# A graph layer with a routed feed-forward: top-two choice on raw logits, one-hots scaled on ScalarE, and the first slot's order

**Profile.** How to read it: one execution, slowest core, us unless ns; L and a number is a source line. 1 busy time by engine, 2 the same in 40 slices (tenths; PEclk the granted TensorE clock), 3 DMA queues, 4 the chain that set the end, 5 groups by cost and what they waited for, 6 DMA issues and landing times. The chain is left out here.

```text
span 1966.8 us, 32803 instructions
## 1 busy us (share of the span) xinstructions
PE 1523.4 (77%) x9094; PEld 1198.7 (61%) x9094; DVE 1437.6 (73%) x3110; ACT 1080.5 (55%) x2380; POOL 1218.8 (62%) x1151
## 2 busy tenths in 40 slices
PE   7748577776777767667777776644999999999997
PEld 5535455554544545445554554533889888989896
DVE  7777777877778777787777777898666666666664
ACT  5656666656666566666656663761443434343443
POOL 1277777777777777777777775102456565656553
PEclk9967877777777776877777767775999999999999
DMA  5554545445464454554546453287233333333322
GB/s 166 171 147 126 141 140 164 132 140 156 138 165 137 134 153 140 164 143 135 147 139 166 121 135 91 98 297 202 32 50 50 50 50 50 50 50 50 50 42 34
DMA packets 142715, 233.44 MB, mean 119 GB/s; under 512 B 31143, under 2 KB 107569, under 8 KB 141361
## 3 DMA queue, kind: packets, MB, share of 16 engines
q0 software_dynamic: 62848, 147.68, 31.5%
q1 hardware_dynamic: 69765, 81.13, 13.4%
q10 hardware_dynamic: 9932, 2.52, 0.7%
HBM read 188.94 MB, written 43.15 MB: 118 GB/s over the span
## 5 line engine op out<-in xcount | busy, mean ns | idle before, releaser
L1050 POOL DMA_INDIRECT gather_ring<-node_table,src_slot x880 | 843.7, 959 | 268.4 <-issue 260.6
L1143 PE MATMUL bank<-gather_ring,onehot 128*128 128x264 f32 x1760 | 660.0, 536 | 296.8 <-DVE acc L1068 293.7
L1143 PEld LDWEIGHTS bank<-gather_ring,onehot 128*128 128x128 f32 x1760 | 440.1, 265 | 466.3 <-DVE acc L1068 362.7
L1068 DVE TENSOR_TENSOR acc<-acc,bank 128x264 f32 x880 | 377.5, 429 | 168.9 <-DVE acc L1068 112.3
L1991 POOL DMA_INDIRECT out_rows<-y,token_idx x105 | 202.2, 1926 | 221.7 <-DMA out_rows<-y,token_idx 157.9
L1959 ACT ACTIVATE hid<-bank,cols 128x256 f32<-128x256 f32 (+1 forms) x448 | 209.8, 550 | 141.8 <-PE bank L1907 138.8
L1907 PE MATMUL bank<-xe,w_hi 128*128 128x256 f16 (+1 forms) x1792 | 284.6, 267 | 0.9 <-ACT hid L1959 0.5
L1924 PE MATMUL bank<-w,hid_hi 128*128 x1680 | 278.3, 273 | 0.1
L1164 ACT ACTIVATE onehot<-iota_free,neg_dst 128x128 f32<-128x128 f32 x880 | 267.3, 386 | 0.0
L1095 DVE TENSOR_TENSOR gather_ring<-gather_ring,bank 128x2048 f32<-128x2048 f32 x110 | 250.5, 2277 | 2.0 <-ACT bank L1181 2.0
L1181 ACT ACTIVATE bank<-zbuf 128x64 f32<-128x64 f32 x110 | 25.0, 228 | 401.0 <-DVE zbuf L1090 401.0
(11 more groups left out here) (284 smaller groups left out, 1765.5 us busy)
## 6 DMA issues: line engine op xcount, KB each, us to landing
w_stage<-in_L_ffn_W SPq DMA_DIRECT2D x16, 1024.0 KB, 6.9
gather_ring<-node_table,src_slot POOLq DMA_INDIRECT x880
dst_row<-dst_rows SPq DMA_DIRECT2D x110, 128.0 KB
w_split<-w_out SPq DMA_DIRECT2D x32, 256.0 KB, 3.1
w<-w_split SPq DMA_DIRECT2D x8, 1024.0 KB, 12.6
node_table<-acc SPq DMA_DIRECT2D x24, 264.0 KB
xt<-in_x SPq DMA_DIRECT2D x24, 256.0 KB, 2.9
r_ring<-in_x SPq DMA_DIRECT2D x6, 896.0 KB, 10.7
```

Source lines behind the costliest of these rows:

```text
L1050: e.indirect_dma_start(out=gather_ring[:, b % GB, j, :], out_offset=None, in_=node_table, in_offset=bass.IndirectOffsetOnAxis(ap=src_slot[ ...
L1068: e.tensor_tensor(a, a, bank[AGG[s % len(AGG)]][:, 0:ROW].rearrange("p (a c) -> p a c", a=1), ALU.add).then_inc(added, 1)
L1143: e.matmul(bank[AGG[s % len(AGG)]][:, 0:ROW], onehot[:, b % OHB, j, :], gather_ring[:, b % GB, j, :], start=True, stop=True).then_inc(summ ...
```

**Starting point.**

| What | Value |
|---|---|
| median of three executions | 1969.24 us |
| profiled execution, its own time | 1968.7 us |
| its span | 1966.8 us |
| TensorE busy | 1523.4 us (77%) |
| VectorE busy | 1437.6 us (73%) |
| ScalarE busy | 1080.5 us (55%) |
| GpSimd busy | 1218.8 us (62%) |
| mean granted TensorE clock | 0.821 |

**Reference program.**

```python
# x: 6250 x 256, 106250 edges; after a graph attention layer, with its residual:
xt = layernorm(x)                        # without gain
logits = xt @ Wr + br                    # 8 experts
probs = softmax(logits)
top_p, top_idx = top_k(probs, 2)
weights = top_p / top_p.sum(-1)
xn = layernorm(xt)
xe = xn * ln_g[e] + ln_b[e]
y_e = gelu(xe @ W1[e] + b1[e]) @ W2[e] + b2[e]     # 256 -> 1024 -> 256
out = x + sum over the two chosen e of weights * y_e
```

**Change tried.** The added logits and their scaling by the first norm's factor move from the routing into the end of `vector_x1`. The softmax goes: the two largest logits are taken as they are, and the weights come from the exponential of their difference. The one-hots lie in a ring of four. VectorE no longer multiplies `tile_hot` by the token number; ScalarE does, tile by tile, after it has issued the stores of `meta`. In the feed-forward stage TensorE turns the first slot before it waits for the experts' numbers, and VectorE splits it before it makes the column tables.

```diff
-        lane_hot = hot.take("lane_hot", [P, 2, P, 7], F16)
-        tile_hot = hot.take("tile_hot", [P, 2, FT, 7], F16)
-        assert hot.at <= small.at + 7 * ROW * 4
+        HOTS = 4
+        lane_hot = hot.take("lane_hot", [P, HOTS, P, 7], F16)
+        tile_hot = hot.take("tile_hot", [P, HOTS, FT, 7], F16)
+        assert hot.at <= small.at + 2 * 7 * ROW * 4
...
@@ vector_x1 @@
             variances(1)
+            pr = prob[:, :, :]
+            e.wait_ge(logits_kept, NT)
+            vector_order.of(e.tensor_tensor(pr, pr, logits[:, :, :], ALU.add))
             second(1)
+            e.wait_ge(vector_order.sem, vector_order.n)
+            vector_order.of(e.tensor_tensor(pr, pr, rs1[:, :].rearrange("p (n a) -> p n a", a=1).broadcast_to([P, NT, NE]),
+                                            ALU.mult))
             gains(1)
@@ vector_route @@
-            tt(pr, pr, logits[:, :, :], ALU.add)
-            tt(pr, pr, per_tile(rs1[:, :]), ALU.mult)
             tt(pr, pr, per_expert(br_row[:, :]), ALU.add)
-            reduce_e(peak, pr, ALU.max)
-            e.tensor_tensor(pr, pr, per_tile(peak), ALU.subtract).then_inc(logits_shifted, 1)
-            e.wait_ge(exps_made, 1)
-            reduce_e(peak, pr, ALU.add)
-            chain(e, e.reciprocal(peak, peak))
-            tt(pr, pr, per_tile(peak), ALU.mult)
             for c, best in enumerate((w0, w1)):
                 F3 = first[:, c, :, :]
                 reduce_e(best, pr, ALU.max)
+                if c:
+                    e.tensor_tensor(peak, w1, w0, ALU.subtract).then_inc(logits_shifted, 1)
...
-                    chain(e, e.scalar_tensor_tensor(pr, F3, -2.0, pr, ALU.mult, ALU.add))
+                    chain(e, e.scalar_tensor_tensor(pr, F3, FAR_BELOW, pr, ALU.mult, ALU.add))
...
-            tt(peak, w0, w1, ALU.add)
-            chain(e, e.reciprocal(peak, peak))
-            vector_order.of(e.tensor_tensor(meta[:, :, 0:1].rearrange("p n a -> p (n a)"), w0, peak, ALU.mult))
-            e.tensor_tensor(meta[:, :, 1:2].rearrange("p n a -> p (n a)"), w1, peak, ALU.mult).then_inc(meta_made, 1)
+            e.wait_ge(exps_made, 1)
+            chain(e, e.tensor_single_scalar(w0, peak, 1.0, ALU.add))
+            chain(e, e.reciprocal(w1, w0))
+            vector_order.of(e.tensor_copy(meta[:, :, 0:1].rearrange("p n a -> p (n a)"), w1))
+            e.tensor_tensor(meta[:, :, 1:2].rearrange("p n a -> p (n a)"), peak, w1, ALU.mult).then_inc(meta_made, 1)
...
-            e.wait_ge(rows_stored[0], 16)
+            for i in range(2):
+                e.wait_ge(rows_stored[i], 16)
             for i in range(TOP * GROUPS):
                 g, c = divmod(i, TOP)
-                if i >= 2:
-                    e.wait_ge(hots_used, i - 1)
-                vector_order.of(e.tensor_tensor(tile_hot[:, i % 2, :, :], iota_tile[:, :, :],
-                                                for_hot(spot16[:, 1, c, tiles(g)], FT), ALU.is_equal))
-                vector_order.of(e.tensor_tensor(lane_hot[:, i % 2, :, :], iota_lane[:, :, :],
-                                                for_hot(spot16[:, 0, c, tiles(g)], P), ALU.is_equal))
-                e.wait_ge(vector_order.sem, vector_order.n)
-                e.tensor_tensor(tile_hot[:, i % 2, :, :], tile_hot[:, i % 2, :, :], for_hot(tok16[:, tiles(g)], FT),
-                                ALU.mult).then_inc(hots_made, 1)
+                if i >= HOTS:
+                    e.wait_ge(hots_used, i - HOTS + 1)
+                e.tensor_tensor(tile_hot[:, i % HOTS, :, :], iota_tile[:, :, :],
+                                for_hot(spot16[:, 1, c, tiles(g)], FT), ALU.is_equal).then_inc(tile_hots_made, 1)
+                e.tensor_tensor(lane_hot[:, i % HOTS, :, :], iota_lane[:, :, :],
+                                for_hot(spot16[:, 0, c, tiles(g)], P), ALU.is_equal).then_inc(hots_made, 1)
...
-            vector_columns(e)
@@ tensor_stage3 @@
                 e.wait_ge(hots_made, i + 1)
+                e.wait_ge(tokens_set, i + 1)
@@ scalar_stage3 @@
             sds(1)
+            for g in range(2):
+                rows(g)
             e.wait_ge(logits_shifted, 1)
-            e.activation(prob[:, :, :], prob[:, :, :], ACT.Exp).then_inc(exps_made, 1)
-            for g in range(GROUPS):
+            e.activation(top[:, 0, :], top[:, 0, :], ACT.Exp).then_inc(exps_made, 1)
+            for g in range(2, GROUPS):
                 rows(g)
             e.wait_ge(meta_made, 1)
             e.dma_start(x_rows[0:(NT - 1) * P, D:XROW].rearrange("(n p) c -> p n c", p=P), meta[:, 0:NT - 1, :]
                         ).then_inc(meta_stored, 16)
             e.dma_start(x_rows[(NT - 1) * P:N, D:XROW], meta[0:LAST, NT - 1, :]).then_inc(meta_stored, 16)
+            for i in range(TOP * GROUPS):
+                e.wait_ge(tile_hots_made, i + 1)
+                for j in range(NG):
+                    n = i // TOP * NG + j
+                    made = e.activation(tile_hot[:, i % HOTS, :, j], tile_hot[:, i % HOTS, :, j], ACT.Copy,
+                                        scale=tok_no[:, n:n + 1])
+                made.then_inc(tokens_set, 1)
             e.wait_ge(experts_known, 1)
@@ vector_ffn @@
-            for s in range(2):
-                columns(s)
-            split_input(0)
+            split_input(0)
+            vector_columns(e)
+            e.wait_ge(vector_order.sem, vector_order.n)
+            for s in range(2):
+                columns(s)
@@ tensor_ffn @@
+            for i in range(3):
+                e.wait_ge(rows_stored[i], ROWS_STORED[i])
+            turn(0)
             e.wait_ge(experts_known, 1)
-            turn(0)
```

More of the change, by code:

```diff
@@ L276, in build_gnn_moe @@
         br_row = tail.take("br_row", [P, NE])
-        tok16 = tail.take("tok16", [P, NT], F16)
+        tok_no = tail.take("tok_no", [P, NT])
         valid = tail.take("valid", [P, NT])
@@ L1220, in build_gnn_moe @@
         STORED = [16 * (1 if rows_of((g + 1) * NG - 1) == P else 2) for g in range(GROUPS)]
-        ROWS_STORED = sum(STORED[1:])
+        ROWS_STORED = (STORED[0], STORED[1], sum(STORED[2:]))
         def wait_x_again(e, g):
@@ L1232, in build_gnn_moe @@
         rows_made = sem("rows_made")
-        rows_stored = [sem(f"x_rows_stored{i}") for i in range(2)]
+        rows_stored = [sem(f"x_rows_stored{i}") for i in range(3)]
         logits_shifted, exps_made, chosen_made, ranked, totals_done = (
@@ L1236, in build_gnn_moe @@
         meta_made, meta_stored = sem("meta_made"), sem("meta_stored")
-        hots_made, hots_used, idx_made, experts_known = (
-            sem(n) for n in ("hots_made", "hots_used", "idx_made", "experts_known"))
+        tile_hots_made, tokens_set, hots_made, hots_used, idx_made, experts_known = (
+            sem(n) for n in ("tile_hots_made", "tokens_set", "hots_made", "hots_used", "idx_made", "experts_known"))
         w2_ready, b2_loaded = sem("w2_ready"), sem("b2_loaded")
@@ L1342, in vector_norm @@
             chain(e, e.tensor_scalar(below[:, :], iota_free[:, :], part[:, 0:1], None, ALU.is_gt))
-            e.tensor_tensor(tok16[:, :], tok_in_block[:, 0:NT], valid[:, :], ALU.mult).then_inc(below_made, 1)
+            e.tensor_tensor(tok_no[:, :], tok_in_block[:, 0:NT], valid[:, :], ALU.mult).then_inc(below_made, 1)
             e.wait_ge(sd_made, 1)
@@ L1512, in vector_route @@
             by_tile = "p n e -> p e n"
-            e.wait_ge(logits_kept, NT)
             e.wait_ge(vector_order.sem, vector_order.n)
-            tt(pr, pr, logits[:, :, :], ALU.add)
-            tt(pr, pr, per_tile(rs1[:, :]), ALU.mult)
             tt(pr, pr, per_expert(br_row[:, :]), ALU.add)
-            reduce_e(peak, pr, ALU.max)
-            e.tensor_tensor(pr, pr, per_tile(peak), ALU.subtract).then_inc(logits_shifted, 1)
-            e.wait_ge(exps_made, 1)
-            reduce_e(peak, pr, ALU.add)
-            chain(e, e.reciprocal(peak, peak))
-            tt(pr, pr, per_tile(peak), ALU.mult)
             for c, best in enumerate((w0, w1)):
@@ L1664, in tensor_stage3 @@
                 e.wait_ge(hots_made, i + 1)
+                e.wait_ge(tokens_set, i + 1)
                 for j in range(NG):
-                    made = e.matmul(bank[LIST][:, b * FT:(b + 1) * FT], lane_hot[:, i % 2, :, j], tile_hot[:, i % 2, :, j],
+                    made = e.matmul(bank[LIST][:, b * FT:(b + 1) * FT], lane_hot[:, i % HOTS, :, j], tile_hot[:, i % HOTS, :, j],
                                     start=(at == 0 and j == 0),
@@ L1757, in sync_stage3 @@
                 e.wait_ge(rows_made, g + 1)
-                store(x_rows, acc, g, rows_stored[min(g, 1)])
+                store(x_rows, acc, g, rows_stored[min(g, 2)])
             for ee in range(EARLY_W2, NE):
@@ L1862, in vector_ffn @@
             e.wait_ge(experts_known, 1)
-            for i in range(2):
-                e.wait_ge(rows_stored[i], (STORED[0], ROWS_STORED)[i])
+            for i in range(3):
[3 more added lines that the diff above has]
```

(2 more changed lines are left out.)

**Outcome.** The kernel now needs 2.0% more time.

| | before | after |
|---|---|---|
| median | 1970.25 us (8 executions) | 2011.62 us (8 executions, 2007.93 to 2013.62) |
| ratio | | 1.0205, 95% interval 1.0192 to 1.0217 |
| span of the profiled execution | 1966.8 us | 2012.4 us |
| ScalarE busy | 1080.5 us | 1121.4 us |
| TensorE busy | 1523.4 us | 1513.7 us |

The changed kernel is 41.4 us slower by the medians. The forecast had the direction and +22 us; its range ended at 1998 us.

What follows compares the result with a forecast made beforehand. The prediction took the non-overlapped stretch to move the end one for one, with ScalarE, blocked by a held issue, as limit in list building. 1969.2 + 24 - 0.2 = 1993, taken as 1992 us; range 1969 to 1998.

Steps and rivals of the forecast that it cites:

- the direction: Whole kernel: slower by over 0.2%, chance 0.72; within 0.2% 0.14; faster by over 0.2% 0.14.
- Routing without softmax, first one-hot 4.5 us sooner: Routing: 3.3 us goes, two more VectorE operations of 0.6 us move into waits; first one-hot about 4.5 us sooner, near 1329.
- The held issue blocks ScalarE, in order: ScalarE's queue, right ahead of the scaling: second weights store's issue, held 26.77 us before, keeps the scaling from starting near 1333.
- The end of the hold: ScalarE's queue: the held issue, issued some 2 us sooner, lets go near 1354.7; scaling then ends near 1382.
- 98 scaling operations at 0.28 us, 27.4 us in all: List building: ScalarE's small operations of 105 columns, estimated from 0.30 us for 128 columns, make ScalarE the limit.
- First slot turned and split first, 0.2 us at most: Feed-forward start: gains 0.2 us at most, as TensorE turns slot two, rows at 1372.4, before the first slot's matmuls.
- The sum: Whole kernel: 1969.2 + 24 - 0.2 = 1993 us, taken as 1992 for slightly cheaper small operations.
- my stretch (+23.7): Non-overlapped stretch from logits to first slot: lists end at 1383.4 against 1359.5, +24, less 0.2 at the first slot.
- The strongest way to a faster kernel: List building: hold doesn't stop scaling, 98 operations at 0.22 us take 21.6 us; lists 3.5 us sooner, about 1965.5 us.

**Why the prediction missed: right path and right direction, one operation priced a third too low.**

The main cause of the slowdown: the multiplication of the one-hots by the token number, moved from VectorE to ScalarE, put 98 operations of 0.417 us behind a store whose issue kept ScalarE idle for 24.6 us. With that multiplication put back on VectorE and the rest of the change kept, the kernel took 1968.1 us against 2011.6 for the changed one and 1971.6 for the kernel before. So this part costs 43.5 us and the rest of the change gains 3.5 (ratio 0.998, interval 0.9971 to 0.999). Of the 43.5 us, taking only the idle time away gave back 24.0 to 24.9, and making only the operations cheaper 14.1; both together were not tried.

The first matmul of the feed-forward stage, counted from the square root that opens the routing, in all six profiles:

| kernel | until first matmul | median time |
|---|---|---|
| before | 67.97 us | 1970.25 us |
| changed | 107.90 us | 2011.62 us |
| changed, the stores of meta on SyncE | 82.39 us | 1986.69 us |
| changed, small store of meta first | 82.51 us | 1987.61 us |
| changed, tile_hot contiguous | 91.84 us | 1997.55 us |
| changed, multiplication on VectorE | 65.07 us | 1968.10 us |

Point by point:

- **Routing without softmax, first one-hot 4.5 us sooner.** Right: 27.97 us after the square root before (1333.66 - 1305.69), 23.42 us after (1332.92 - 1309.50), 4.55 us sooner. It bought nothing in the changed kernel, since ScalarE, not VectorE, decided from there on.
- **The held issue blocks ScalarE, in order.** Right, and shown twice: with the two stores issued by SyncE, and with only their order swapped, the gap of 24.6 us went and the kernel took 24.9 and 24.0 us less. In the kernel before the same issue was held for 26.77 us without costing anything, because nothing but a late load stood behind it. The Trainium skill (DMA: Bandwidth & Descriptors, "Issuing engines are not separate DMA queues") says that the sequencer time of starting a transfer is usually small beside the transfer. The issue behind the store of 6144 short runs is a case where it was not: 29.97 us in this trace, for a transfer of 1.7 KB.
- **The end of the hold.** Slightly off: I had it end 49.0 us after the square root (1354.7 on the clock of the kernel before); it ended at 51.57. I had the issue come some 2 us earlier than before and be held as long; it came 2.6 us earlier in the stretch (21.60 and not 24.24 us after the square root), but was held 3.2 us longer. This term missed by 2.6 us.
- **98 scaling operations at 0.28 us, 27.4 us in all.** This is the step that failed. They took 40.91 us, 0.417 us each: 13.5 us more. I took the price from an operation on 128 contiguous float32 numbers (0.30 us apart) and scaled it by length. But the numbers of one tile lie 7 float16 numbers, 14 bytes, apart. With the same operation on a contiguous layout it took 0.274 us each (26.88 us) and the kernel 14.1 us less; so scaling by length came out right for contiguous numbers, and the layout is the missing 0.143 us, about 1.4 ns per number (0.143 us / 105). The Trainium skill (SBUF — State Buffer, "Door 1: The DMA port swizzle", the note on cachelines) says that SBUF has lines of 16 bytes and that each access which crosses to a new line pays a penalty; at 14 bytes apart, worked out from that figure as an estimate, seven steps in eight cross one. The two layouts agree with that in direction. The same note puts the stride that is still free at 8 bf16 numbers; read as covering 7 float16 numbers, that disagrees with the measured 0.417 against 0.274 us. None of the runs tells lines of 16 bytes from another reason for which strides are slow.
- **First slot turned and split first, 0.2 us at most.** Right: from the first gather to the first matmul 11.07 us before and 10.82 us after. TensorE turned the second slot first, whose rows came last.
- **The sum.** Its two missed terms, 13.5 and 2.6 us, are 16.1 us of the 16.2 us between my stretch (+23.7) and the measured one (+39.9). The range of 1969 to 1998 us held no case for a slower operation; its upper side should have been priced from a layout not seen in the trace, and was not.
- **The strongest way to a faster kernel**, scaling unblocked and at 0.22 us per operation, needed two things that both turned out false. Unblocked alone gave 1987 us, contiguous alone 1998 us, both slower than before.
- **What I didn't think of:** with the lists known sooner, the gathers wait for the store of the gate weights. With the multiplication on VectorE the list was known at 1360.9 us, but the held store landed only in time for a first gather at 1365.10 us. Before, the gather followed the list by 0.3 us, so 3.9 us of the 4.55 us by which the routing was shorter went there. The changed kernel hides this, since its lists come some 45 us later. So even with nothing of ScalarE's work behind it, the held issue was on the path; whether the small store first would give these 3.9 us back was not tried.

Left open: how much a queue takes before it holds an issue, and what the kernel would take with both the hold and the stride gone, which was not tried.

**What to carry to other kernels.**

An engine that is idle in the busy table can still be unable to take work: look for a long issue on its own queue, and at what would stand behind it, before moving anything there. Put a store of many short runs last among an engine's issues, not ahead of another one, and check what waits for it to land. Price an operation from a row with the same stride and element size, not only the same length, and when none exists widen the range on the slow side.

**What the runs showed of the hardware that was unexpected.**

- A store of 6144 short runs (96 KB) was issued in 0.38 us, and the next issue on the same queue was held for 26.77 to 29.97 us in four profiles, with the transfer engines full of rows and W2. During these holds 5929 to 6040 packets of that queue moved, so the hold lasted nearly as long as the large store's own transfer. With the stores on SyncE, 8 us later and with the loads of W2 behind them, the two issues took 2.63 and 10.48 us. That fits a hold that depends on what else the transfer engines carry, but the queue and the moment changed with it, so it is not shown. In its last 4 us the engines were busy for only 0.2 of the time on average.
- The row operations that stand ahead of the held issue in ScalarE's program ran on during the hold (10 of them, 5.00 us), and what came later in it waited.
- On ScalarE, 105 float16 numbers 14 bytes apart cost 0.417 us and 105 next to each other 0.274 us, reading and writing in place. Laid out contiguously, the same numbers made VectorE's comparison slower, 0.92 and not 0.60 us; the compared value then repeats along the innermost direction, and whether that or another operand's layout does it was not separated.
- TensorE's matmuls of 105 columns read the same `tile_hot`: seven of them took 1.33 us with its numbers 14 bytes apart and 0.80 us with them next to each other, at a granted clock of 0.50 (1.2 GHz) in both.
